# Expert mixtures on two alternating PSUM banks, expert products taken one by one, and a new order of steps

## The chip, the cores and the metric

The program runs on all 8 cores of one Trainium2 chip. Each core handles 2 of the 16 batches, and nothing is exchanged between cores. The time is the device time in microseconds (us) of the slowest core. TensorE is PE in the rows, VectorE is DVE, ScalarE is ACT, GpSimd is POOL and SyncE, whose queue carries every DMA, is SP.

## What is computed

A decoder of four layers is applied to x of shape 16 x 128 x 128 in float32, with 16 heads of width 8. Each of its 12 steps normalises x and adds its result to it. Cut to the steps that matter here:

```python
x = x + L0_attn; x = x + L0_xattn; x = x + L0_ffn     # rotary attention, retention, butterfly MLP
x = x + L1_attn; x = x + L1_xattn; x = x + L1_ffn     # filter and code, masked attention, linear mixture
x = x + L2_attn; x = x + L2_xattn; x = x + L2_ffn     # relative attention, relu attention, attention + linear mixture
x = x + L3_attn; x = x + L3_xattn; x = x + L3_ffn     # geodesic attention, single-head attention, MLP mixture

# a linear mixture: 8 experts of 128 x 128, two of them chosen for each token
out = sum(gate[:, e] * (x @ We[e].T + be[e]) for e in range(8))
# the MLP mixture: 8 experts with a hidden width of 512, two of them chosen for each token
for e in range(8):
    h = relu(x @ W1[e] + b1[e]); y = h @ W2[e] + b2[e]
    out = out + y * gate[:, e]                        # gate is 0 for an expert that is not chosen
```

Every expert is computed for every token; an expert that is not chosen has a gate of zero.

## The kernel before

Three lanes share a core: lanes 0 and 1 are its two batches (128 tokens each), and lane 2 runs 8 tokens of batch 0 through layer 0 only, because a number that the filter of layer 1 needs (`fractal`) is taken from them. Lane 1 leads and lane 0 follows.

Each engine has a class of stages whose methods are Python generators, one step for each `yield`. `interleave` (line 97) merges the generators of an engine by a string of digits in `ORDER` (line 62): each digit names the program whose next step is issued. In the string of TensorE, 0 to 2 are the lanes, 3 and 4 the butterfly stages of the weights, 5 the position table, 6 the fractal number, 7 the weights that are lifted (one product of 512 columns each), and 8 the fillers: 110 products of the identity matrix with itself (line 1707) that keep TensorE active where it would wait. An engine executes its steps strictly in this order, so a step that waits holds everything behind it on its engine. Cross-engine order is kept by semaphores.

PSUM has eight banks: `own0` to `own2` (one for each lane), and five in `core`, four of which hold the groups of attention scores; the fifth, `aside`, takes keys and values. `take_bank` (line 351) makes TensorE wait until the bank's last reader is done.

In a linear mixture (line 695) `linear_experts` (589) writes four experts of 128 columns into `own[u]`; VectorE adds them to x one after another (`add_linear_experts`, 973, by `add_expert`, 969); the second four go into the same bank, so they wait for `y_taken`. Then the gates are transposed (`gate_transpose`, 579), copied by ScalarE, multiplied with the biases of the experts (`gate_bias`, 584), and that product is added last. 

In the MLP mixture (757) `mlp_hidden` (596) makes one expert's four hidden planes in `own[u]`, ScalarE puts their ReLU into `pT` (1269), and the next expert of the lane waits for it. After four experts `mlp_out` (605) makes their four outputs in `own[u]`, 16 products, and VectorE adds the four (983). The second four follow in the same way, then the gates' transpose, the bias product and `last_result` (906), after which SP writes x out (`keep`, 1688).

In relative attention SP writes position scores to DRAM and reads them back shifted (`write` 1665, `read` 1675); SP's steps have an order string too. In geodesic attention ScalarE runs, for each lane, two `cosine_logs` (1300), then `angles` (1309) with another table of functions, and `kernel_values` (1322) with the first table again.

## Time and profile before

| what | value |
|---|---|
| median of 3 runs | 302.24 us (301.57 to 302.7) |
| the profiled execution, its own time | 304.59 us |
| its span, slowest core (1) | 302.8 us |
| spans of the 8 cores | 290.7 to 302.8 us |
| PE busy, weight loads | 244.5 us (81%), 171.0 us |
| DVE, ACT, POOL busy | 174.7, 115.5, 38.5 us |

The busy shares are averages over stages with different limits. In the chain that ended last PE has 51% of the span, DVE 22% and ACT 14%, so no engine limits the whole. The stages lie in time as follows on core 1: layer 0 to about 67 us, filter and code to 84, masked attention to 103, the linear mixture to 119, relative attention to 160, relu attention to 182, attention with the second linear mixture to 211, geodesic attention to 257, single-head attention to 263, and the MLP mixture to the end. Where lanes overlap the borders are lane 1's or lane 0's by a few us.

### The profile page before, as it was taken

To read this page: it belongs to the slowest core of one execution; us is meant where nothing else is said; L and a number is where in the kernel's file an instruction comes from. 1 tells how busy PE (TensorE), PEld (TensorE's weight loads), DVE (VectorE), ACT (ScalarE), POOL (GpSimd) and SP (SyncE) were. 2 spreads that over 40 slices of the span, in tenths; PEclk is the share of its full clock that TensorE was granted. 3 is DMA by queue.
4 is the path that set the end of the run, shared out by engine and by line. 5 is a ranking of instruction groups with operands and counts; after the bars stand their busy time and mean duration, and the time that the engine had idled before them with its cause. 6 is when DMAs were issued, how large, how long until landed. Compare 5 with 4: busy or idle time off the path is not lost.

```text
span 302.8 us, 4534 instructions; the slowest of 8 cores (290.7 to 302.8 us)
## 1 busy us (share of the span) xinstructions
PE 244.5 (81%) x1754; PEld 171.0 (56%) x1754; DVE 174.7 (58%) x503; ACT 115.5 (38%) x246; POOL 38.5 (13%) x70
## 2 busy tenths in 40 slices
PE   7588999787998979899399997986605267699898
PEld 6364689574444544546358564543103166599897
DVE  1568958757366775535674977987554626422112
ACT  1112442176513412331014253322399992251410
POOL 5315404012200000203002002100000000200000
PEclk9999999999999976999758999999555559999999
DMA  6999960000000000569700000000000000000000
GB/s 166 264 374 317 347 233 3 0 3 0 0 3 2 0 2 0 133 179 247 136 1 2 0 0 2 0 3 0 1 0 0 2 0 0 0 2 2 0 2 17
DMA packets 11319, 18.52 MB, mean 61 GB/s; under 512 B 561, under 2 KB 9793, under 8 KB 10657
## 3 DMA queue, kind: packets, MB, share of 16 engines
q1 hardware_dynamic: 11298, 18.23, 20.6%
q8 instruction: 14, 0.23, 0.3%
q14 instruction: 7, 0.06, 0.1%
HBM read 14.95 MB, written 3.28 MB: 60 GB/s over the span
## 4 chain that ended last, share of the span: by engine, by line
PE 51%; DVE 22%; ACT 14%; issue 5%; DMA 5%; POOL 2%; SPq 2%; POOLq 0%; DVEq 0%; ACTq 0%
PE core L441 5%; PE own L611 5%; PE own L1707 4%; PE own L601 4%; PE core L450 4%; PE own L468 3%; DVE x_all L970 3%; DVE hs L860 3%; DVE pT L861 3%; ACT L1450 3%; PE core L424 3%; DMA sx<-shift 2%; PE own L593 2%; DVE xn L804 2%; PE core L1720 2%
## 5 line engine op out<-in xcount | busy, mean ns | idle before, releaser
L1707 PE MATMUL own<-first 128*128 128x128 f32 x220 | 39.9, 318 | 0.0
L1707 PEld LDWEIGHTS own<-first 128*128 128x128 f32 x220 | 34.2, 225 | 8.6 <-issue 8.1
L1234 ACT ACTIVATE sx<-core 128x512 f32<-128x512 f32 (+1 forms) x44 | 23.8, 559 | 33.1 <-PE core L450 32.6
L1470 POOL TENSOR_TENSOR rs<-mv,minus_half 128x1 f32<-128x1 f32 (+1 forms) x27 | 14.8, 550 | 154.0 <-DVE mv L798 154.0
L970 DVE SCALAR_TENSOR_TENSOR x_all<-own,gate,x_all 128x128 f32<-128x128 f32 x48 | 16.8, 350 | 27.8 <-PE own L611 23.2
L450 PE MATMUL core<-first,pT 128*128 128x128 f32 x160 | 25.5, 294 | 7.8 <-DVE pT L882 5.0
L450 PEld LDWEIGHTS core<-first,pT 128*128 128x128 f32 x160 | 19.1, 149 | 14.3 <-DVE pT L861 6.2
L860 DVE TENSOR_REDUCE hs<-core 128x4 f32<-128x512 f32 (+1 forms) x36 | 22.5, 624 | 7.0 <-PE core L441 6.9
L441 PE MATMUL core<-kX,qk 32*128 32x512 f32 (+1 forms) x88 | 23.9, 666 | 2.1 <-ACT qk L1212 0.9
L468 PE MATMUL own<-sx,v 128*32 128x128 f32 (+1 forms) x416 | 20.9, 292 | 5.4 <-DVE v L1044 5.4
L861 DVE TENSOR_TENSOR pT<-core,hs 128x512 f32<-128x512 f32 (+1 forms) x36 | 22.8, 632 | 1.0
L468 PEld LDWEIGHTS own<-sx,v 128*32 128x32 f32 (+1 forms) x416 | 14.0, 117 | 12.2 <-DVE v L1044 5.9
L1189 ACT COPY xnT<-own 128x128 f32<-128x128 f32 (+1 forms) x24 | 6.1, 258 | 34.4 <-PE own L358 34.1
L804 DVE TENSOR_SCALAR xn<-x_all,mv,rs 128x128 f32<-128x128 f32 (+2 forms) x27 | 13.3, 496 | 8.6 <-POOL rs L1470 8.3
L1476 POOL TENSOR_TENSOR kX<-qk,first 128x512 f32<-128x512 f32 x10 | 11.4, 1141 | 54.0 <-ACT qk L1201 43.5
L601 PE MATMUL own<-xnT,later 128*128 128x128 f32 x128 | 15.6, 280 | 1.0 <-DVE x_all L970 0.8
L601 PEld LDWEIGHTS own<-xnT,later 128*128 128x128 f32 x128 | 14.9, 191 | 1.5 <-DVE x_all L970 1.0
L611 PE MATMUL own<-later,pT 128*128 128x128 f32 x128 | 14.7, 275 | 0.0
L1272 ACT ACTIVATE pT<-own 128x512 f32<-128x512 f32 x16 | 9.5, 596 | 13.3 <-PE own L601 13.3
L358 PE MATMUL own<-first,xn 128*128 128x128 f32 (+1 forms) x24 | 8.0, 341 | 8.1 <-DVE xn L804 6.3
L611 PEld LDWEIGHTS own<-later,pT 128*128 128x128 f32 x128 | 14.4, 191 | 0.0
L358 PEld LDWEIGHTS own<-first,xn 128*128 128x128 f32 (+1 forms) x24 | 3.5, 149 | 17.7 <-DVE xn L804 12.4
(261 smaller groups left out, 416.6 us busy)
## 6 DMA issues: line engine op xcount, KB each, us to landing
later<-in_later SPq DMA_DIRECT2D x1, 2404.5 KB, 21.6
later<-in_later SPq DMA_DIRECT2D x1, 2244.0 KB, 27.2
stages<-in_stages SPq DMA_DIRECT2D x2, 1024.0 KB, 13.1
later<-in_later SPq DMA_DIRECT2D x1, 2048.0 KB, 32.7
sx<-shift SPq DMA_DIRECT2D x8, 256.0 KB, 6.0
shift<-sx SPq DMA_DIRECT2D x4, 384.0 KB, 4.8
shift<-pT SPq DMA_DIRECT2D x4, 384.0 KB, 4.9
stages<-in_stages SPq DMA_DIRECT2D x2, 512.0 KB, 10.4
```

The costliest lines, as they stand in the source:

```text
L441: nc.tensor.matmul(by_head(out, PER_GROUP), qk[u][group_rows(g), 0:n], masked_keys(u)[group_rows(g)], start=mask is None, stop=True).then_ ...
L450: last = nc.tensor.transpose(out, rows, ident)
L468: last = nc.tensor.matmul(own[u][rows:rows + 32, t * 128:t * 128 + n], v32[u][0:n, pair, 2 * b:2 * b + 2, :], sx[u][0:n, h * 128:h * 128 + ...
L601: last = nc.tensor.matmul(plane(own[u], c), field("L3_ffn_W1")[:, a:a + 128], xnT[u][:, :], start=True, stop=True)
L611: last = nc.tensor.matmul(plane(own[u], i), plane(pT[u], i * 4 + c), field("L3_ffn_W2")[:, a:a + 128], start=(c == 0), stop=(c == 3))
L804: nc.vector.tensor_scalar(xn[u][0:n, at], x[:, at], mv[u][0:n, 0:1], rs[u][0:n, 1:2], ALU.subtract, ALU.mult)\
L860: yield from self.after(nc.vector.tensor_reduce(m, s, AX, ALU.max))
L861: nc.vector.tensor_tensor(group_heads(summed[u], g, n), s, per_head(m, n), ALU.subtract)\
L970: return nc.vector.scalar_tensor_tensor(out=self.x[u], in0=y, scalar=gate[u][:, e:e + 1], in1=self.x[u], op0=ALU.mult, op1=ALU.add)
L1234: nc.scalar.activation(group_heads(sx[u], g, n), group_heads(core, g, n), ACT.Exp, scale=HSCALE)\
L1470: nc.gpsimd.tensor_tensor(rs[u][0:n, 1:2], mv[u][0:n, 1:2], minus_half[0:n, :], ALU.pow).then_inc(rstd_ready[u], 1)
L1707: nc.tensor.matmul(filler_out[:, 0:128], ident, ident, start=True, stop=True)
```

## The change

- `mlp_hidden` writes to one of two banks of `core` for each lane (0 and 1 for lane 0, 2 and 3 for lane 1), alternating from expert to expert, and the hidden planes of experts 4 to 7 go into `sx`.
- `mlp_out` runs for one expert at a time on TensorE. Its semaphore for VectorE is still raised after each fourth expert.
- In the MLP mixture the gates are transposed and multiplied with the biases right after the first two hidden products, and VectorE adds that product first; the last four experts' sum is the result.
- In the linear mixtures the second four experts go into `aside`, so they no longer wait for the sums of the first four, and the gates' transpose waits only for those.
- The order strings of all five engines are new.

```diff
     "sync":
-        "21110010010",
+        "11001120001",
...
             def linear_experts(self, u, weight, b):
                 if b == 1:
-                    self.wait(y_taken[u])
-                nc.tensor.matmul(own[u][:, :], xnT[u][:, :], field(weight)[:, b * 512:b * 512 + 512],
-                                 start=True, stop=True).then_inc(h_psum[u], 1)
+                    self.take_bank(ASIDE, y_taken[u], 2)
+                nc.tensor.matmul(aside[:, :] if b == 1 else own[u][:, :], xnT[u][:, :],
+                                 field(weight)[:, b * 512:b * 512 + 512], start=True, stop=True).then_inc(h_psum[u], 1)
             def mlp_hidden(self, u, e):
-                self.wait(gate_taken[u] if e == 0 else y_taken[u] if e == FOUR else h_ready[u])
+                self.take_bank(2 * u + e % 2, h_ready[u], 1 if e == 0 else 2)
                 for c in range(4):
                     a = (e * 4 + c) * 128
-                    last = nc.tensor.matmul(plane(own[u], c), field("L3_ffn_W1")[:, a:a + 128], xnT[u][:, :],
+                    last = nc.tensor.matmul(plane(bank(2 * u + e % 2), c), field("L3_ffn_W1")[:, a:a + 128], xnT[u][:, :],
                                             start=True, stop=True)
-            def mlp_out(self, u, part):
-                self.pe.wait_ge(later_in[2], 16)
+            def mlp_out(self, u, e):
                 self.wait(h_ready[u])
-                for i in range(FOUR):
-                    for c in range(4):
...
+                if e % FOUR == 0:
+                    self.pe.wait_ge(later_in[2], 16)
+                    self.wait(y_taken[u])
+                for c in range(4):
...
+                if e % FOUR == FOUR - 1:
+                    last.then_inc(y_psum[u], 1)
...
             def mlp_mixture(self, u):
                 yield self.norm_transpose(u)
                 yield self.router(u, "L3_ffn_W_router")
-                for part in range(2):
-                    for e in range(part * FOUR, part * FOUR + FOUR):
-                        yield self.mlp_hidden(u, e)
-                    yield self.mlp_out(u, part)
-                yield self.gate_transpose(u)
+                self.wait(gate_taken[u])
+                yield self.mlp_hidden(u, 0)
+                yield self.mlp_hidden(u, 1)
+                yield self.early_gate_transpose(u)
                 yield self.gate_bias(u, "L3_ffn_b2")
+                for e in range(EXPERTS):
+                    yield self.mlp_out(u, e)
+                    if e + 2 < EXPERTS:
+                        yield self.mlp_hidden(u, e + 2)
```

Read with the names of the steps, the strings order these places anew (lane:step):

```
ACT, geodesic   before  1:logs 1:logs 1:angles 0:rows 1:kernel 0:logs 0:logs 0:angles 1:oT 0:kernel
                after   0:rows 1:logs 1:logs 0:logs 0:logs 0:angles 1:angles 1:kernel 0:kernel 1:oT
SP, relative    before  lifted row, 1:write 1:write 1:read, 0:write 0:write, 1:read, 0:read, keep 1, 0:read, keep 0
                after   1:write 1:write, 0:write 0:write, 1:read 1:read, lifted row, 0:read 0:read, keep 0, keep 1
PE, MLP start   before  1:E0, 0:norm, 0:router, 0:E0, 1:E1 ...
                after   1:E0 1:E1, 0:norm, 1:gates, 0:router, 1:bias, 0:E0 0:E1, 0:gates, 1:out0 ...
PE, MLP end     before  ... 1:out(4 to 7) 0:out(4 to 7) 1:gates 1:bias 0:gates 0:bias, 16 fillers in between and behind
                after   ... 0:out6 0:out7 1:out6 1:out7, 12 fillers behind
```

On VectorE, layer 0's normalisation of lane 0 now stands ahead of lane 1's rotation of keys and queries. Of the nine lifted products four more are issued before lane 2's butterfly product, and none is left among the steps of filter and code.

## Rows read from the trace of the kernel before

**Rows 1.** Spans and granted TensorE clock of two cores.

```profile
core 1: 302.8 us, clock 0.899
core 7: 300.7 us, clock 0.875
```

**Rows 2.** Chain that ended last, core 1, MLP mixture: start, us, what.

```profile
266.61 6.63 PE own L601 x56
288.81 7.22 PE own L611 x64
```

**Rows 3.** Timeline of the MLP mixture: start, us, engine, line, work, [idle before].

```profile
263.72 1.16 PE L601 MATMUL own<-xnT,later 128*128 128x128 f32 x8 [0.27 <-DVE gate L941]
266.54 6.70 PE L601 MATMUL own<-xnT,later 128*128 128x128 f32 x56
...
269.58 0.60 ACT L1272 ACTIVATE pT<-own 128x512 f32<-128x512 f32 x1 [0.35 <-PE own L601]
...
282.12 6.70 PE L601 MATMUL own<-xnT,later 128*128 128x128 f32 x56 [0.78 <-DVE x_all L970]
...
296.13 1.51 DVE L970 SCALAR_TENSOR_TENSOR x_all<-own,gate,x_all 128x128 f32<-128x128 f32 x4 [2.07 <-PE own L611]
...
297.69 0.27 PE L581 MATMUL own<-first,gate 128*8 128x128 f32 x1 [0.48 <-DVE x_all L970]
...
298.72 3.84 PE L1707 MATMUL own<-first 128*128 128x128 f32 x32
298.90 0.29 DVE L908 TENSOR_TENSOR x_all<-x_all,own 128x128 f32<-128x128 f32 x1 [1.07 <-PE own L587]
```

**Rows 4.** Waits of SP's queue at the end, core 1; landing of the output.

```profile
SPq L1527 <- PEq L1527: 1.8, 1, 1.8
```

```profile
DMA to landing us min/median/max: 1.6/1.6/1.6
```

**Rows 5.** Geodesic attention: table loads between 212 and 250 us, then the timeline.

```profile
L1450 ACT ACT_TABLE_LOAD x4 | 5.1, 1283 | 0.1
```

```profile
218.69 1.15 ACT L1305 ACTIVATE pT<-sx,first 128x1024 f32<-128x1024 f32 x1 [1.75 <-DVE sx L1022]
...
247.40 1.99 ACT L1331 ACTIVATE sx<-sx 128x1024 f32<-128x1024 f32 x2
```

**Rows 6.** Timeline behind geodesic attention, lane 0's values and its sum.

```profile
252.02 1.10 PE L468 MATMUL own<-sx,v 128*32 128x128 f32 x32 [0.83 <-DVE v L1044]
...
256.68 0.29 DVE L904 TENSOR_TENSOR x_all<-x_all,own 128x128 f32<-128x128 f32 x1 [0.19 <-PE own L366]
```

**Rows 7.** Timeline of layer 2's mixture, lane 0.

```profile
206.95 1.05 PE L593 MATMUL own<-later,xnT 128*128 128x512 f32 x2
...
209.67 0.27 PE L581 MATMUL own<-first,gate 128*8 128x128 f32 x1 [1.67 <-DVE x_all L970]
...
210.88 0.29 DVE L904 TENSOR_TENSOR x_all<-x_all,own 128x128 f32<-128x128 f32 x1 [0.25 <-PE own L587]
```

**Rows 8.** Timeline of relative attention: first sum, the wait for reads, SP's issues.

```profile
135.29 2.28 SPq L1672 DMA_DIRECT2D shift<-pT  x2
...
136.68 0.69 DVE L880 TENSOR_TENSOR pT<-core,sx 128x512 f32<-128x512 f32 x1 [1.46 <-PE core L441]
...
137.61 7.27 SPq L1684 DMA_DIRECT2D sx<-shift  x6
...
146.33 0.69 DVE L880 TENSOR_TENSOR pT<-core,sx 128x512 f32<-128x512 f32 x1 [5.38 <-DMA sx<-shift]
```

**Rows 9.** Stretches of core 1: window, length, busy of PE, PEld, DVE, ACT, POOL, clock, DMA.

```profile
144.00:148.00 4.00, 0.00 (x0) 0.00 (x0) 1.60 (x3) 0.00 (x0) 0.00 (x0) 0.86 1.15 223
148.00:152.00 4.00, 3.40 (x16) 2.75 (x18) 3.86 (x7) 0.88 (x2) 0.00 (x0) 0.50 0.16 28
...
266.00:302.00 36.00, 34.62 (x295) 33.66 (x296) 8.07 (x35) 10.30 (x20) 0.00 (x0) 1.00 0.02 5
```

**Rows 10.** Timeline of the start of layer 0 on VectorE.

```profile
12.43 3.87 DVE L804 TENSOR_SCALAR xn<-x_all,mv,rs 8x128 f32<-8x128 f32 x2
```

More of the change, by code:

```diff
@@ L577, in router, with early_gate_transpose @@
                                  start=True, stop=True).then_inc(gate_psum[u], 1)
+            def early_gate_transpose(self, u):
+                self.pe.wait_ge(gates_ready[u], 1)
+                nc.tensor.transpose(own[u][0:EXPERTS, 0:128], gate[u][:, 0:EXPERTS], ident)\
+                    .then_inc(attT_psum[u], 1)
             def gate_transpose(self, u):
@@ L699, in mixture @@
                 yield self.gate_bias(u, name + bias)
+                self.seen.next(y_taken[u])
             def linear_mixture(self, u):
@@ L946, in gates_start, with gates_finish @@
                 yield from self.after(nc.vector.max_index(gidx[u][:, :], top, logits))
-            def gates_finish(self, u, over_chosen):
+            def gates_finish(self, u, over_chosen, last=False):
                 self.seen.next(gate_max[u])
@@ L966, in gates_finish @@
                                                             op0=ALU.mult, op1=ALU.mult)
-                yield from self.after(chosen)
+                if last:
+                    chosen.then_inc(gates_ready[u], 1)
+                    yield
+                    self.dve.wait_ge(gates_ready[u], 1)
+                else:
+                    yield from self.after(chosen)
             def add_expert(self, u, y, e):
@@ L975, in add_linear_experts @@
                 for c in range(4):
-                    ins = self.add_expert(u, plane(own[u], c), 4 * b + c)
+                    ins = self.add_expert(u, plane(aside if b == 1 else own[u], c), 4 * b + c)
                     if c < 3:
@@ L988, in mlp_out, with add_gate_bias @@
                         yield from self.after(ins)
-                ins.then_inc(y_taken[u], 1)
+                if part == 1:
+                    ins.then_inc(x_done[u], 1)
+                    yield
+                else:
+                    ins.then_inc(y_taken[u], 1)
+                    yield
+                    self.wait(y_taken[u])
+            def add_gate_bias(self, u):
+                self.wait(y_psum[u])
+                nc.vector.tensor_tensor(self.x[u], self.x[u], own[u][:, 0:128], ALU.add).then_inc(y_taken[u], 1)
                 yield
@@ L1170, in mlp_mixture @@
                 yield from self.gates_start(u, "L3_ffn_b_router")
-                yield from self.gates_finish(u, True)
+                yield from self.gates_finish(u, True, last=True)
                 self.seen.next(h_ready[u], EXPERTS)
                 self.seen.next(h_psum[u], EXPERTS)
+                yield from self.add_gate_bias(u)
                 for part in range(2):
                     yield from self.mlp_out(u, part)
-                yield self.last_result(u)
         class ScalarStages:
@@ L1270, in mlp_hidden @@
                 self.wait(h_psum[u])
-                at = e % FOUR * 512
-                nc.scalar.activation(pT[u][:, at:at + 512], own[u][:, :], ACT.Relu).then_inc(h_ready[u], 1)
+                nc.scalar.activation(expert_hidden(u, e), bank(2 * u + e % 2), ACT.Relu).then_inc(h_ready[u], 1)
             def unit_squares(self, u):
@@ L1429, in mlp_mixture @@
                 yield self.gates(u)
-                for e in range(EXPERTS):
+                yield self.mlp_hidden(u, 0)
+                yield self.mlp_hidden(u, 1)
+                yield self.take_gates(u)
+                for e in range(2, EXPERTS):
                     yield self.mlp_hidden(u, e)
-                yield self.take_gates(u)
             def later_weights(self):
```

40 lines of the change are left out of this document (22 added, 18 removed).

## The prediction

> **What bounds the kernel now.** I read the spans of the cores first: core 1 is the slowest, with core 7 2.1 us behind it [rows 1], so what one core alone gains doesn't move the time. Next the chain that ended last, backwards from the end. Its last 30 us are products of the MLP mixture with nothing between them [rows 2], at the full clock [rows 9]. The timeline of that stretch shows what one product costs and where TensorE waits [rows 3], and the waits of SP's queue show what follows the last instruction that matters [rows 4]. Ahead of it the chain runs on ScalarE in geodesic attention, from the first log to the last exponential [rows 5], and then through the last lane's short steps [rows 6]. Further up it crosses a wait for the reads of the shifted position scores [rows 8]. So the limits are three: TensorE at the end, ScalarE before it, and latencies of lanes, with one DMA wait, in the middle.
>
> **The end.** Two banks for the hidden products should gain nothing by themselves: a ReLU takes 0.60 us [rows 3], an expert's hidden product takes 6.70 / 7 = 0.96 us, and with the other lane's product between them TensorE is never late for it. The edit matters because it frees `own[u]`, so that three small things move.
> (1) Inside the stage. From the eighth product's start at 266.54 to the last output at about 296.0 are 29.5 us. They hold 15 hidden products at 0.96 and 16 outputs at 7.22 / 8 = 0.90 [rows 2, 3], together 28.8, and 0.78 us of wait for the sums of four experts, which now lie beside TensorE's work. In the new order one more hidden product (1:E1) lies ahead of lane 0's first one, in the gap that ends at 266.54 (the first product ended at 264.88 [rows 3]). Against that, two transposes and two bias products come in, estimated at 0.3 to 0.9 us with the wait for lane 0's gates. 14 x 0.96 + 16 x 0.90 + 0.6 = 28.4: 1.1 us less. The new wait, the fifth output for the sums of the first four, holds all of TensorE's queue; the sums take 1.51 us [rows 3], and two hidden products of 1.9 us stand ahead of it, so it is covered by 0.3 us.
> (2) Behind the last output. The four sums end at 297.64; transpose, copy, bias product and last sum end at 299.19 [rows 3]. They go: 1.5 us less. The four sums themselves remain, since VectorE is told only after four experts: the change doesn't add an expert as soon as it is done.
> (3) Fillers. SP waits 1.8 us for TensorE behind the output's landing [rows 4], because 16 fillers (32 records, 3.84 us from 298.72 [rows 3]) run after the last bias product. Now 12 of them start at the last output and last 2.9 us, while sums and write take 1.51 + about 0.1 + 1.6 [rows 3, 4]. The write ends last, and the 1.8 us go.
> Sum of the end: -4.4 us, on every core alike.
>
> **Geodesic attention and the mixture ahead of it.** Between 212 and 250 us there are four table loads of 1.28 us [rows 5]: lane 1's angles and kernel, then lane 0's. The new order does all logs, then both angles, then both kernels, with two loads: -2.6 us of a ScalarE run that has hardly a gap from 218.69 to 249.39. The price is that lane 0's rows must be ready before lane 1's first log. Here the mixture of layer 2 helps. Lane 0's gates are transposed only after eight sums, with 1.67 us of idle TensorE ahead, and its last sum starts at 210.88, 1.21 us after that transpose [rows 7]; now the second four sums follow the first at once and the transpose is behind the fourth, so lane 0 gains this 1.2 and the 1.05 us of its second product with the hand-over, about 1.2, for which its second block of sums waits [rows 7], together 2.4. With both lanes' preparations in turn I place the first log 0 to 2 us earlier, and I take 1.6, and the end of the last exponential 4.2 earlier. A part is given back. Lane 1's values come only after its later kernel, and lane 0's value products (1.10 us at 252.02 [rows 6]) stand in TensorE's queue behind lane 1's output product, which waits for steps on VectorE and ScalarE. Lane 0's sum came 7.3 us after the last exponential's end (256.68 against 249.39 [rows 5, 6]); by the same durations in the new order it comes 10.5 to 11.5 after it. Net: -0.4 to -1.2, taken as -0.9. If nothing is given back it is -4.2; if the first log isn't earlier, +1.
>
> **Relative attention.** VectorE waits 5.38 us for a read [rows 8], as lane 1's second read is issued behind lane 0's writes, whose last waits for position scores. Now all four writes are issued first and then all reads; and the free bank in layer 1's mixture ends lane 0's mixture some us earlier, so its writes come earlier too. Lane 1's first read, which let the sum at 136.68 start [rows 8], moves behind lane 0's writes: by their issue of 2.28 us and landing I estimate 2 to 3.5 us later. The gain is 5.4 less this, bounded by 0 and 5.4; I take 2.5 on core 1, and 2.0 for the slowest, as the others' waits must fall as well.
>
> **Start and filter.** VectorE's normalisations of lanes 2 and 0 took 3.87 us [rows 10], where I estimate 0.7 for the two from short operations such as the 0.29 us sum of rows 3; they overlapped POOL's products. Moved ahead of lane 1's rotation, they are out of the way, and the scores start up to 3 us earlier. That an instruction of VectorE in a two-port mode is blocked for the whole length of one of GpSimd's is what the Trainium skill says (SBUF — State Buffer, Who interferes with whom); by that rule the start would gain all of the 3.2 us, and the trace agrees so far. Against it, four lifted products of about 1 us and one hidden product of lane 0 now lie ahead of lane 2's butterfly output, on which the fractal number hangs, and come back in part when filter and code has none. I take 0, with 2 us to either side.
>
> **The sum.** -4.4 - 0.9 - 2.0 + 0 = -7.3 us of core 1's span of 302.8: 295.5. The execution's own time was 304.59, 1.8 above its span and 2.35 above the median. Taken off the median, -7.3 gives 294.9 us.
>
> **Rivals.**
> *Only the end is gained.* What the middle gains is lost between the lanes, or another core becomes the slowest. Core 7 is only 2.1 us behind [rows 1]. For it: every lane hand-over in the new order was placed by guessed durations, mine too. Against: two table loads are gone for certain. 302.24 - 4.4 = 297.8, and up to 300.7.
> *More than forecast.* Nothing is given back behind the kernels (-4.2 in place of -0.9) and the whole read wait goes (-5.4 for -2.0): 294.9 - 3.3 - 3.4 = 288.2.
> *No change.* The end's 4.4 us are met by about as much lost in the middle: lane 0's rows hold ScalarE's first log by 2 us, and the start loses 2: 302.
> *Slower: the clock.* In 144 to 148 us TensorE had nothing to do, and in the next window the granted clock was 0.50, the 1.2 GHz level, with TensorE busy for 3.40 of 4 us [rows 9]. Counted in the order strings, the new order has 10 fillers where 23 lay between relative attention's scores and relu attention, one for five in relu attention, and 7 for 16 between the cosines and single-head attention. If the low level reaches into relu attention or to the MLP mixture, dense work there takes twice as long: a dense stretch of 15 us at the low level costs 7.5 us and eats the gain, and one of 20 us costs 10 and gives 302.24 - 7.3 + 10 = 304.9. It decides from about 15 us of added low clock in dense work. Against it: the last 36 us are dense, at 1.00 [rows 9], and more fillers lie in layer 1 and in front of the cosines.
> The Trainium skill (TensorE: Matmul & The Clock Gate, Part 1) says that the clock is set by how busy TensorE has lately been and falls to half when it idles. By that rule fewer fillers speak against this change; the trace agrees at 144 to 152 us [rows 9].
>
> **Chances and range.** Forecast, 292 to 297.5: 0.47. Only the end, 297.5 to 300.7: 0.22. More, below 292: 0.16. No change, 300.7 to 303.7: 0.08. Slower: 0.07. A measurement of this kernel tells about 0.5% (1.5 us) from no change. Faster is 0.47 + 0.22 + 0.16 = 0.85. For 8 in 10 the range takes in the second case to 300.5 and most of the third: 289.5 to 300.5.
>
> **What would show it.** The end: hidden and output products alternating with no wait over 0.5 us, no bias product behind the last output, and SP's last wait on its own write. If the fifth output waits, (1) is wrong. Geodesic: two loads instead of four, and the last exponential some 4 us nearer to the mixture's end; lane 0's sum 10.5 to 11.5 us after it. Relative: the wait for a read below 3 us, the first sum 2 to 3.5 us later. The clock: windows at 0.50 behind 165 us, or in the MLP mixture, would make the forecast wrong; so would a core other than those of rows 1 that waits for something new.

## The result: 3.7% slower, and the profile after

The changed kernel takes 314.37 us (311.68 to 319.97), the kernel before 302.03 us beside it: a ratio of 1.0369, 95% interval 1.0332 to 1.0406. The forecast was 294.9 us. The profiled execution took 311.68 us, its slowest core 309.9. (Some executions of either kernel have the cores of one die at a lower clock and run longer; the ratio is of the others alone, and so isn't 314.37 over 302.03.)

The spans and clocks of two cores of the changed kernel, against [rows 1]:

```profile
core 0: 309.9 us, clock 0.829
...
core 5: 297.0 us, clock 0.879
```

All cores have a lower mean clock than core 1 before (0.899), and the slowest has the lowest. To see where the time went I laid the same marks on the timelines of all 8 cores of every kernel. The table has medians of the 8 cores in us: the first copy of the filter's matrix (`circ`), from there to masked attention's first mask, to the first router of layer 1, to the first shift write, to the first shifted sum and to the norm's first step behind the last one, to layer 2's first linear product, to its last; from the first log to the last exponential; from there to the first hidden product of the MLP mixture, to its last output, to the end of the span.

| kernel | circ at | to mask | router | write | 1st sum | last sum | linear | its last | log to exp | hidden | output | end |
|---|---|---|---|---|---|---|---|---|---|---|---|---|
| before | 72.6 | 11.1 | 18.6 | 18.5 | 14.3 | 18.9 | 35.7 | 10.2 | 30.7 | 14.6 | 32.3 | 6.8 |
| after | 76.0 | 14.2 | 20.2 | 18.3 | 22.7 | 16.0 | 38.4 | 7.6 | 27.3 | 15.6 | 32.1 | 3.6 |

From layer 2's mixture on the changed kernel is faster, and nearly everything ahead of it is slower. The loads of tables and the ends of the two runs on ScalarE, core 0 (groups by line, then the timeline), with lane 0's sum, against [rows 5, 6]:

```profile
L1485 ACT ACT_TABLE_LOAD x2 | 2.6, 1283 | 0.0
```

```profile
231.21 1.15 ACT L1338 ACTIVATE pT<-sx,first 128x1024 f32<-128x1024 f32 x1 [0.33 <-DVE sx L1056]
...
256.56 1.99 ACT L1364 ACTIVATE sx<-sx 128x1024 f32<-128x1024 f32 x2
...
268.04 0.29 DVE L922 TENSOR_TENSOR x_all<-x_all,own 128x128 f32<-128x128 f32 x1
...
273.88 0.49 PE L652 MATMUL own<-pT,attT 128*128 128x128 f32 x2 [0.36 <-ACT attT L1282]
274.20 1.95 PE L612 MATMUL core<-xnT,later 128*128 128x128 f32 x16
275.99 0.61 PE L1742 MATMUL own<-first 128*128 128x128 f32 x4
276.58 0.33 PE L364 MATMUL own<-first,xn 128*128 128x128 f32 x1
...
278.32 1.95 PE L612 MATMUL core<-xnT,later 128*128 128x128 f32 x16
...
302.48 3.79 PE L624 MATMUL own<-later,sx 128*128 128x128 f32 x32
...
306.38 1.51 DVE L994 SCALAR_TENSOR_TENSOR x_all<-own,gate,x_all 128x128 f32<-128x128 f32 x4 [0.28 <-PE own L624]
```

Two loads are left of four, and the log-to-exponential run is 27.3 us long where it was 30.7. Behind the last output nothing stands but four sums: 306.27 to 309.9 are 3.6 us, before 6.8. In relative attention VectorE waits for a read nearly twice as long as in [rows 8], and ahead of it SP issues all four writes and then the eight reads, with only the lifted row between them. VectorE, then SP's queue:

```profile
155.01 0.69 DVE L898 TENSOR_TENSOR pT<-core,sx 128x512 f32<-128x512 f32 x1 [10.28 <-DMA sx<-shift]
...
144.80 1.30 SPq L1707 DMA_DIRECT2D shift<-pT  x2
146.21 4.72 SPq L1719 DMA_DIRECT2D sx<-shift  x4
150.97 0.48 SPq L1695 DMA_DIRECT2D later<-in_lifted  x1
151.55 4.52 SPq L1719 DMA_DIRECT2D sx<-shift  x4
```

The windows of core 0 (columns as in [rows 9]) show the clock. It is 0.80 in a window in which TensorE was busy for 2.25 of 4 us, ahead of the filter, and then stays at the lower level (1.2 GHz) into masked attention, up to 102 us. It is low again from 129 to 170 us, the whole of relative attention, and from 180 to 187. In the MLP mixture it is full, as before.

```profile
72.00:76.00 4.00, 2.25 (x11) 1.99 (x12) 2.67 (x11) 2.02 (x5) 1.30 (x2) 0.80 0.00 0
76.00:80.00 4.00, 4.00 (x16) 1.99 (x14) 0.96 (x3) 0.80 (x3) 0.16 (x1) 0.50 0.00 0
80.00:84.00 4.00, 4.00 (x14) 2.40 (x15) 1.47 (x5) 0.00 (x0) 0.00 (x0) 0.50 0.00 0
...
148.00:152.00 4.00, 0.00 (x0) 0.00 (x0) 0.00 (x0) 0.00 (x0) 1.01 (x1) 0.50 0.89 209
...
160.00:164.00 4.00, 4.00 (x12) 2.17 (x11) 3.90 (x7) 0.60 (x1) 0.00 (x0) 0.50 0.13 26
...
270.00:306.00 36.00, 35.07 (x292) 33.24 (x292) 10.73 (x50) 12.30 (x27) 1.10 (x2) 1.00 0.01 1
```

Two theories, then. By the order: each stretch loses by the order of its own steps. By the clock: orders that leave TensorE idle let its clock fall, and the dense work behind pays.

### The profile page after: what moved, and what is told of

It is laid out like the page before. It is cut to its first block, busy times and chain, and to the rows that moved or that the text cites. A ratio compares the mean times of both kernels' runs of the same rounds, so it can differ in the third digit from the quotient of the medians.

```text
span 309.9 us, 4534 instructions; the slowest of 8 cores (297.0 to 309.9 us)
## 1 busy us (share of the span) xinstructions
PE 254.6 (82%) x1754; PEld 177.8 (57%) x1754; DVE 174.3 (56%) x503; ACT 113.6 (37%) x244; POOL 38.7 (12%) x70
## 3 DMA queue, kind: packets, MB, share of 16 engines
q1 hardware_dynamic: 11298, 18.23, 20.6%
## 4 chain that ended last, share of the span: by engine, by line
PE 59%; DVE 17%; ACT 12%; DMA 5%; issue 2%; SPq 2%; POOL 1%; DVEq 0%; ACTq 0%
PE core L447 8%; PE own L1742 7%; PE core L456 7%; PE own L624 5%; PE core L612 5%; PE own L474 4%; PE core L430 4%; DMA bias_rest<-in_biases 3%; DVE x_all L994 2%; PE core L1755 2%; DMA sx<-shift 2%; PE core L1762 2%; DVE pT L879 2%; PE own L364 2%; DVE hs L878 2%
## 5 line engine op out<-in xcount | busy, mean ns | idle before, releaser
L1742 PE MATMUL own<-first 128*128 128x128 f32 x220 | 43.5, 326 | 0.0
L456 PE MATMUL core<-first,pT 128*128 128x128 f32 x160 | 29.5, 326 | 14.5 <-DVE pT L900 9.6
L1268 ACT ACTIVATE sx<-core 128x512 f32<-128x512 f32 (+1 forms) x44 | 23.5, 559 | 36.5 <-PE core L456 36.0
L456 PEld LDWEIGHTS core<-first,pT 128*128 128x128 f32 x160 | 22.7, 168 | 21.0 <-DVE pT L900 9.9
L447 PE MATMUL core<-kX,qk 32*128 32x512 f32 (+1 forms) x88 | 29.7, 752 | 2.7 <-POOL kX L1511 1.8
L878 DVE TENSOR_REDUCE hs<-core 128x4 f32<-128x512 f32 (+1 forms) x36 | 22.5, 625 | 13.9 <-PE core L447 13.9
L474 PEld LDWEIGHTS own<-sx,v 128*32 128x32 f32 (+1 forms) x416 | 14.0, 114 | 26.3 <-DVE v L1078 20.2
L994 DVE SCALAR_TENSOR_TENSOR x_all<-own,gate,x_all 128x128 f32<-128x128 f32 x32 | 11.1, 349 | 17.1 <-PE own L624 16.3
L1223 ACT COPY xnT<-own 128x128 f32<-128x128 f32 (+1 forms) x24 | 6.1, 257 | 36.1 <-PE own L364 36.0
L612 PE MATMUL core<-xnT,later 128*128 128x128 f32 x128 | 16.5, 276 | 0.0
L612 PEld LDWEIGHTS core<-xnT,later 128*128 128x128 f32 x128 | 15.3, 192 | 0.1
L430 PE MATMUL core<-rel,qvT 32*128 32x512 f32 x32 | 14.3, 1011 | 0.0
L447 PEld LDWEIGHTS core<-kX,qk 32*128 32x128 f32 (+1 forms) x88 | 8.2, 213 | 9.0 <-issue 3.7
L898 DVE TENSOR_TENSOR pT<-core,sx 128x512 f32<-128x512 f32 x8 | 5.5, 688 | 12.4 <-DMA sx<-shift 10.3
L1074 DVE TENSOR_REDUCE hs<-sx 128x8 f32<-128x1024 f32 x4 | 4.9, 1216 | 12.3 <-ACT sx L1364 12.3
```

The lines of the kernel that those rows point to most:

```text
L430: nc.tensor.matmul(bank(b), qvT[u][group_rows(g), later:later + SEQ], head_positions(later)[group_rows(g), :], start=True, stop=True)\
L447: nc.tensor.matmul(by_head(out, PER_GROUP), qk[u][group_rows(g), 0:n], masked_keys(u)[group_rows(g)], start=mask is None, stop=True).then_ ...
L456: last = nc.tensor.transpose(out, rows, ident)
L474: last = nc.tensor.matmul(own[u][rows:rows + 32, t * 128:t * 128 + n], v32[u][0:n, pair, 2 * b:2 * b + 2, :], sx[u][0:n, h * 128:h * 128 + ...
L612: last = nc.tensor.matmul(plane(bank(2 * u + e % 2), c), field("L3_ffn_W1")[:, a:a + 128], xnT[u][:, :], start=True, stop=True)
L878: yield from self.after(nc.vector.tensor_reduce(m, s, AX, ALU.max))
```

## The experiments

All runs have the code of the changed kernel. What differs is the order: for each engine the steps up to a stage are taken from one order string and the steps that are left from the other. Fillers go with the string they come from, and `FILLERS` is set to their number. A diff of the strings would fill pages, so most edits are given by stage. Ratios are to the kernel before, of the same chip and hour.

### Which stretch loses

```diff
-every stage in the changed order, 110 fillers
+end_only:       all stages as before, MLP mixture changed; 105 fillers
+from_update:    up to relative attention as before, changed from relu attention on; 109
+front_only:     changed up to layer 1's mixture, then as before, MLP mixture changed; 131
+relative_only:  relative attention (with SP's order) and MLP mixture changed, all else as before; 80
```

> The changed kernel's code and its order from the first step of the mixture of MLPs on; every step ahead of that in the order of before. Theory of the stages (each stretch gains or loses by its own order and the parts add up): the last mixture keeps its gain, 302.0 less 3.3 behind the last output and 1.1 inside it, 297.6. Rival, the loss is in the last mixture's code (the bank that alternates, the wait for the gate bias): 302 or above, and the stretch from first hidden layer to last output no shorter than before's 32.3 us.

Measured: 295.16 us, ratio 0.9738 (0.9656 to 0.9819). The rival falls: from hidden product to output it is 32.1 us, and 3.6 to the end. It gains 8.2 us on the kernel before (303.39 us beside it), where I expected 4.4. The marks name 5.3 of them: 3.2 behind the last output, 1.0 in layer 2's mixture (10.2 to 9.2 us), whose second product no longer waits for the sums, and 1.1 in layer 1's (18.5 to 17.4). The rest has no place of its own in the marks, and stays unexplained.

> The order of before up to the attention behind the relative one, that of the changed kernel from there on. My forecast on record for these stages (table loads of the geodesic attention -2.6, first log 1.6 earlier, give-back, end -4.4): 297. What the trace after shows: first log to last exponential 3.3 us less, second linear mixture to first log 2 us less, but 4 to 6 us more ahead of that on cores whose clock was low from 175 to 190 us. If those belong to this order: 297 to 299; if they only follow from the stages ahead: 293 to 295.

Measured: 294.55 us, ratio 0.9714 (0.9647 to 0.9781), faster than both kernels. On end_only it gains only 0.6 us, which is not clear of noise. The loss on the way to layer 2's mixture isn't of this order: that stretch takes 35.9 us here.

> The order of the changed kernel up to the relative attention (layer 0, filter and code, masked attention, first linear mixture) and in the last mixture; between them that of before. Theory of the stages: against the kernel with the last mixture alone it is later by what the first shift write is later in the changed kernel, 8 us (cores' 117.7 to 122.8 became 123.7 to 132.3 us), so 305 to 306, and the clock of TensorE falls to its lower level from about 75 us on some cores as in the changed kernel. Rival, the loss is made in the relative attention and the front is only shifted by slow cores: 298 to 300.

Measured: 308.93 us, ratio 1.0169 (1.0092 to 1.0247), 13.8 more than end_only. On five cores filter and code took 9.5 us, less than before; on cores 1, 3 and 4 they took 15 us and masked attention 19.5 to 25. The loss is in part one of the slowest core: in the profiled executions the median core's span is 297.8 us against 292.3, the slowest one's 305.2 against 292.9.

> The order of the changed kernel in the relative attention (with the order in which the shift is written and read) and in the last mixture alone; the rest is that of before. Theory of the order: the stretch from first shift write to first shifted sum grows from 14 to 17.6 us to 20 or more since the second lane's writes stand ahead of the first lane's second read, and the sums take less, net +3: 300 to 301. Theory of the clock: with 25 fillers fewer, TensorE is at its lower level from 125 to 160 us on all cores and the two attentions there cost another 3 to 5 us: 303 to 305. My forecast on record (-2): 296.

Measured: 307.90 us (304.05 to 309.06, no interval), 12.7 more than end_only. So front and relative attention each cost, taken alone, about as much as the whole change.

### The front: clock, lifts, bias rows

The program is the same on all cores of front_only, but their clocks part. Windows of core 4, then of core 6:

```profile
72.00:75.00 3.00, 0.99 (x8) 0.88 (x8) 2.61 (x12) 1.31 (x4) 1.04 (x1) 1.00 0.00 0
75.00:78.00 3.00, 2.77 (x12) 1.88 (x12) 1.08 (x4) 1.15 (x4) 0.55 (x1) 0.51 0.00 0
...
72.00:75.00 3.00, 1.30 (x9) 1.11 (x9) 2.23 (x11) 1.94 (x5) 0.57 (x2) 1.00 0.00 0
75.00:78.00 3.00, 2.68 (x16) 1.56 (x16) 0.96 (x3) 0.88 (x4) 0.45 (x1) 1.00 0.00 0
```

Core 4's clock fell, core 6's did not. In front of the filter TensorE of core 4 waits for the norm of lane 1:

```profile
74.12 0.33 PE L364 MATMUL own<-first,xn 128*128 128x128 f32 x1 [2.01 <-DVE xn L822]
```

Fillers were then put into that gap.

```diff
 # TensorE's order, lane:step
-0:keys,values            1:norm  fractal
+0:keys,values 8 fillers  1:norm  fractal 2 fillers     (front_fewer)
+0:keys,values 24 fillers 1:norm 10 fillers  fractal    (front_filled)
```

> The run front_only with 34 fillers more on TensorE, 24 in the gap of 2 us ahead of the filter's normed tokens at about 72 us and 10 behind them. Theory of the clock: no core's clock falls at 75 us, the stretch from the filter's matrix to the first router is 28 us on every core instead of 28 on five and 34 to 40 on three, and 308.9 becomes 298 to 301. Theory of the order: 307 to 310, with the clock low on some cores or not.

Measured: 304.36 us, ratio 1.0054 (1.002 to 1.0089). The clock held on all eight cores (9.2 and 18.6 us), but the matrix came at 81.6 us: the fillers were more than the gap. One row of core 4:

```profile
71.37 6.02 PE L1742 MATMUL own<-first 128*128 128x128 f32 x52
```

52 records are 26 fillers, 0.23 us each, where the gap in front_only was 2 us.

> The run front_only with 10 fillers more, 8 in the gap of 2 us ahead of the filter's normed tokens and 2 behind the filter's last side product: front_filled had 34 of 0.24 us each and paid 6 us for them. Theory of the clock: the matrix is ready at 75.5 to 76.5 us, the clock stays up on most cores behind it, and 308.9 becomes 300 to 304. Rival, the clock needs the many fillers: cores with low clock at 75 to 95 us as in front_only, 306 to 309.

Measured: 302.13 us (300.57 to 307.92). Ten fillers give back 6.8 of the 13.8 us (6.2 when each is taken against its own kernel before), a size without an interval. At 75 us the clock holds on all cores; core 7 alone falls for 3 us at 81, and three cores again at about 100. Filter and code take 9.5 us on all but core 7 (11.0), masked attention 18.6 to 20.2. So the clock, and not the length of the order's steps, made nearly half of the front's loss. The other half, 7.0 us over end_only, isn't settled. Two parts are seen: the matrix comes 3.2 us later (75.9 against 72.7), and from the write to the first sum it is 17.2 us for 14.5. But the median core's span is only 2.8 us longer, and the slowest one's 8.6 (301.5 against 292.9).

> The run from_update with the order of the changed kernel in the filter and the code too (the seven lifts that the order of before has between their steps stand in one row ahead of them). Looked for: a kernel better than both. Theory: from the filter's matrix to the masked attention 11.1 becomes 9.5 us since no lift and no copy of one stands in the chain, and the row of lifts hides under VectorE's chain: 294.6 becomes 293. Rival: the row of lifts (7 times 0.5 us on TensorE, as much on ScalarE) delays the matrix by 2 us or the clock falls behind it: 295 to 299.

```diff
 # TensorE's order, lane:step, in the run from_update
-1:ctx 0:out 1:keys ... 0:ctx lift2 lift3 filler ... 1:filter lift4 1:latent lift5 ... 0:side lift8
+lift2 to lift8, 1:ctx 1:keys ... 0:ctx ... 1:filter filler 1:latent ... 6 fillers
```

Measured: 308.21 us, ratio 1.0204 (1.0136 to 1.0271), 13.7 more than from_update. Both things that the rival named happened: the matrix came late, at 79.2 us, and the clock fell behind it on five cores. But the time lies far beyond its 295 to 299, as the matrix lost 7 us and not 2.

> The run from_update with one step of VectorE moved: the first cast of the bias rows stands ahead of the first lane's first score reduction, as in the changed kernel, instead of behind both lanes' rotations. Theory: this step, waiting for the biases' DMA, is the whole 3 us by which the filter's matrix comes later in the changed kernel: 72 becomes 75 us and 294.6 becomes 297 to 298. Rival: the wait is 1 us there (the gap and the cast in the trace after), the other 2 us come from the six lifts of weights that stand ahead of the last growing stage: matrix at 73, time 295 to 296.

```diff
 # VectorE, first 26 steps; 8 is the bias rows
-11021021120111111101028800
+11021021120811111110102800
```

Measured: 294.07 us, ratio 0.9715 (0.9645 to 0.9784), no different from from_update. The wait was made, of 1.2 to 2.2 us on five cores; core 4's row:

```profile
14.46 0.63 DVE L1852 CAST bias_bf<-bias_rest 96x896 bf16<-96x896 f32 x1 [1.92 <-DMA bias_rest<-in_biases]
```

It cost nothing in the end (matrix at 72.4 us, in from_update 71.9). The theory that this wait delays the matrix falls. The rival's 1 us isn't seen clear of noise, and what it says of the lifts this run can't test.

> The changed kernel's code; its order up to the filter (layer 0 and what runs beside it, all nine lifts of weights ahead of the context's keys), that of before from the filter to the relative attention, that of the changed kernel behind it: the run from_update with another start. Theory: this start alone costs the 3 us of the filter's matrix (72.4 becomes 75.4 us), and with the lifts gone from between the filter's steps TensorE is idle there, the clock falls on some cores and 294.6 becomes 302 to 308. Rival: the start costs its 3 us only, 297 to 298.

Measured: 301.65 us, ratio 0.9977 (0.995 to 1.0005), 7.1 more than from_update. Matrix at 75.3 us, and low clock on all eight cores, on core 2 from 72 to 89 us, on the others from 74 to 102: filter and code take 12.4 us and masked attention 23.5, where from_update has 11.1 and 18.6.

> The run start_only with seven of the nine lifts (their products on TensorE and their copies on ScalarE) put back between the steps of filter and code, and the second behind the hidden layer of layer 0; all else is that of start_only. Theory of the lifts: they make both the late matrix and the low clock; matrix at 73, time 295 to 297. Rival: the 3 us are of another step of the start, matrix still at 75.5, but the clock holds: 297 to 299.

```diff
 # TensorE's order, lane:step, in the run start_only
-up6 lift0 to lift5, up7, 2:norm ... 2:out, lift6, 1:out ... fractal, lift7, 1:ctx, lift8 ... 1:filter 1:latent ...
+up6 lift0, up7, 2:norm ... 1:hidden, lift1 ... 0:ctx, lift2 lift3 ... 1:filter, lift4, 1:latent, lift5 ...
```

Measured: 300.54 us, ratio 0.9927 (0.9892 to 0.9961). Half of each theory came true. With products between the filter's steps masked attention is back at 18.6 us on all cores; but the matrix comes at 78.9 us, not 73. TensorE of core 4 shows why it isn't the lifts; the product that transposes the last growing stage (L1780, in from_update L1781), in start_only, start_lifts_back and from_update:

```profile
52.65 5.31 PE L1826 MATMUL core<-later,lift 128*128 128x512 f32 x12
57.80 0.62 PE L1780 MATMUL core<-first,w_up 128*128 128x128 f32 x4
...
59.37 2.92 PE L539 MATMUL own<-xnT,up_mine 128*128 128x8 f32 x24
```

```profile
57.85 0.66 PE L1780 MATMUL core<-first,w_up 128*128 128x128 f32 x4 [4.09 <-DVE w_up L1865]
...
59.50 5.46 PE L539 MATMUL own<-xnT,up_mine 128*128 128x8 f32 x24
```

```profile
53.54 0.66 PE L1781 MATMUL core<-first,w_up 128*128 128x128 f32 x4
```

The six lifts in a row filled a wait of 4 us that was there anyway, for VectorE's growing stages. In the new order the shrinking stages run first and the growing ones later by 4 us, and everything of layer 0's MLP hangs on the last of these. That this order makes the 3 us is read from the rows; putting it back alone wasn't tried. And the idle wait had its own price: the 24 hidden products behind it took 5.46 us, and 2.92 in start_only, behind the lifts. The clock was low there, which explains the matrix at 78.9 us where start_only has 75.3.

### Relative attention: SP's order, TensorE's order, clock

> The run relative_only with the order of before for the shift's writes and reads on SP's queue alone (the first lane's first read ahead of the second lane's writes). Theory of SP's order: the stretch from first write to first shifted sum falls from 22.7 us to 16 to 18, and 307.9 becomes 301 to 303. Theory of the clock: the read comes earlier by 2 to 3 us at most, TensorE stays at its lower level from 115 us on, 305 to 307.

```diff
 # SP: 2 is the lifted row, then write, write, read, read, keep of each lane
-"21100110001"
+"21110010001"
```

Measured: 304.61 us, ratio 1.0074 (1.0025 to 1.0122). The first sum comes 6.2 us earlier (22.7 to 16.5), yet the time falls by 3.3 us only: the sums then take 20.6 us for 18.3.

> The run relative_only with the first half of that attention (up to the content scores; the first lane's projection ahead of the second half of the other lane's linear mixture, position scores and their copies, 20 fillers) in the order of before; the changed order of SP's writes and reads and of the sums stays. Theory of TensorE's order: the first write comes back from 21.0 to 17.4 us behind the first router, with the clock up from 115 us as in end_only, and 307.9 becomes 300 to 303; what is left over end_only (295.2) is SP's order. Rival, the loss is made behind the first write: write 3.6 us earlier, time 305 to 308.

```diff
 # TensorE's order, lane:step (VectorE and ScalarE to match)
-0:linear1 0:gates 1:norm 0:bias 1:projections, 2 fillers, 0:norm 1:positions ...
+1:norm, filler, 1:projections 0:linear1 1:positions ... 6 fillers, 0:norm ...
```

Measured: 304.72 us (303.04 to 305.94, no interval), between what the theory and the rival have. The first write is back at 17.5 us behind the router, on every core, where relative_only has 3.6 us more. Not all of that is order: this run also has 12 fillers more, and its clock is full again at 115 us, where relative_only's stays low. At full clock the stretch takes 18.1 us in the changed kernel (cores 0 to 3 and 7) and 15.9 in the order of before (core 7 of end_only, cores 0 and 6 of from_update). So about 2.3 us are the order's, and the rest goes with the clock. The first sum isn't earlier: 22.5 us behind the write.

> The run write_first with SP's order of before too, so that only the sums of the scores and what stands behind them are in the changed kernel's order. Theory: all of the relative attention's loss is ahead of the first shifted sum; 295 to 297, as end_only. Rival: the changed order of the sums, with 10 fillers where before had 23, lets the clock fall in the next attention: 299 to 302.

Measured: 298.34 us, ratio 0.9849 (0.9743 to 0.9955), between the theory's 295 to 297 and the rival's 299 to 302. Side by side on core 0, write_first and then this run: VectorE (in write_first first the copies of the other lane's two scores, then the leading lane's first shifted sum), then SP's queue.

```profile
127.31 1.29 DVE L885 COPY sx<-core 128x512 f32<-128x512 f32 x2 [4.43 <-PE core L429]
...
130.58 0.69 DVE L885 COPY pT<-core 128x512 f32<-128x512 f32 x1 [0.17 <-PE core L429]
...
141.42 0.69 DVE L897 TENSOR_TENSOR pT<-core,sx 128x512 f32<-128x512 f32 x1 [10.14 <-DMA sx<-shift]
...
128.67 1.25 SPq L1706 DMA_DIRECT2D shift<-sx  x2
131.35 2.13 SPq L1706 DMA_DIRECT2D shift<-pT  x2
133.58 10.43 SPq L1718 DMA_DIRECT2D sx<-shift  x8
```

```profile
134.46 0.69 DVE L897 TENSOR_TENSOR pT<-core,sx 128x512 f32<-128x512 f32 x1 [3.07 <-PE core L446]
...
127.58 1.27 SPq L1718 DMA_DIRECT2D sx<-shift  x2
128.95 1.27 SPq L1706 DMA_DIRECT2D shift<-sx  x2
131.46 2.33 SPq L1706 DMA_DIRECT2D shift<-pT  x2
```

The read that the leading lane needs is issued at 127.58 us or at 133.58, 6.0 us later. Of these 3.4 are the issue of the other lane's two writes, and 2.6 the waits of these writes for the copies of that lane's scores, which end at 128.60 and 131.27. So the price is the issue and the other lane's lag. By these runs SP's order costs 6.4 us (304.7 against 298.3), the order and the fillers ahead of the write 6.3 (304.6 against 298.3), and what is left of the changed stage 3.1 (298.3 against 295.2). These are prices within such pairs and not parts of a sum: together they exceed the 12.7, 298.34 is known to 1.1% only, and SP's order cost 3.3 where the rest of the stage was changed as well. The next attention too is longer here than in end_only, 39.9 us for 36.1, and has its clock low for some 20 us.

> The run relative_only with 126 fillers more on TensorE: 12 at the end of the linear mixture, 34 around the position scores, 80 in the gap of 9 us in which it waits for the first read. Nothing else. Theory of the clock: the granted clock comes back between 115 and 130 us as it does with the order of before, the position scores and both attentions go at full speed, 307.9 becomes 298 to 301. Theory of the order (the second lane's writes stand ahead of the first lane's read, the clock is low because TensorE waits and not the other way round): 306 to 310, the fillers change nothing or cost a few us.

Measured: 310.90 us, ratio 1.0226 (1.017 to 1.0282), though the clock held on all cores. The 80 fillers last some 19 us, in a gap of 9: the run measures the fillers, not the clock. Inconclusive, but for one point: at full clock the stretch to layer 2's mixture takes 37.1 us where relative_only needs 39.9.

> The run relative_sync_back with the 38 fillers that the order of before has in this attention put back, by gaps (14 behind the position scores of either lane, 17 in the wait for the read). Theory of the clock: the next attention falls from 39.9 to 36.5 us, the clock is up from 130 us on, and 304.6 becomes 300 to 302. Theory of the order: 304 to 306; the fillers replace one delay by another, and what is left over the run end_only (3.6 us ahead of the first write, 2 behind it) is the order of TensorE and VectorE.

Measured: 310.26 us, ratio 1.0193 (1.006 to 1.0326): the same number of fillers as before had, and 5.6 us worse than without. The expectation of both theories missed. What the run shows is in its cores. Core 1 (span 293.8 us) and core 4 (305.9 us):

```profile
116.00:120.00 4.00, 3.82 (x17) 1.85 (x18) 1.42 (x3) 1.72 (x4) 0.04 (x1) 1.00 0.00 0
120.00:124.00 4.00, 4.00 (x25) 2.57 (x23) 1.38 (x2) 1.77 (x6) 1.04 (x1) 1.00 0.53 126
124.00:128.00 4.00, 4.00 (x17) 1.42 (x16) 1.31 (x3) 1.76 (x3) 0.00 (x0) 1.00 0.89 248
...
116.00:120.00 4.00, 2.85 (x19) 1.70 (x17) 1.25 (x2) 1.42 (x5) 1.56 (x2) 0.98 0.00 0
120.00:124.00 4.00, 4.00 (x14) 2.24 (x11) 1.29 (x2) 1.88 (x6) 0.55 (x1) 0.50 0.07 17
124.00:128.00 4.00, 4.00 (x10) 1.63 (x9) 0.69 (x1) 1.32 (x4) 0.49 (x1) 0.50 0.73 179
```

Cores 1, 5 and 7 kept the clock and ended at 293.7 to 296.3 us (end_only's cores at 287.7 to 292.9); on cores 0, 2, 4 and 6 it fell between 118 and 122 us, and they ended at 304.1 to 306.6. Core 4 was less busy than core 1 just before its clock fell. From the router to the last sum it is 63.1 us on core 4 and 54.0 on core 1: in one program, in one execution, the clock of this stretch is worth about 9 us, and the time is that of the slowest core. Core 3 fits neither group: it kept the clock until 149 us, had its matrix some 4 us later than cores 1 and 7, and ended at 304.0. Why the clock fell on some cores with the fillers back isn't settled.

> The reverse: the run end_only (order of before except in the last mixture) with the 38 fillers of the relative attention taken out, nothing put in another order. Theory of the clock: the granted clock stays at its lower level from about 110 us on into the next attention, 295.2 becomes 300 to 306. Theory of the order: fillers stand only where TensorE waits anyway, 294 to 296.

Measured: 299.49 us, ratio 0.9896 (0.9805 to 0.9986), 4.3 more than end_only and just below the 300 to 306 of the theory of the clock. The clock was low from 122 to 155 us or later on all cores, and from 110 to 117 on six: some 40 us in place of about 20. The write-to-sum stretch grows from 14.5 to 16.3 us only. That low clock costs less with the order of before than with the new one is a reading from here; no pair of runs changes the clock alone in both.

### In the changed kernel itself

> The changed kernel with ten fillers more on TensorE, 8 in the gap ahead of the filter's normed tokens, 2 behind the filter's last side product (as in front_fewer, which gained 6.8 us by them). Theory of the clock: the clock holds from 75 to 105 us, and 314.4 becomes 306 to 308. Rival, the relative attention's low clock hides or eats the gain: 311 to 315.

Measured: 309.31 us, 5.1 less, but from 304.67 to 324.47 and without an interval: filter and code are back at 9.5 us on five cores, and the clock is full there at 75 us. On cores 0, 1 and 2 they took 11.0, with the clock low from 80 to 84 us.

> The run whole_ten_fillers with the order of before on SP's queue too (the first lane's first read ahead of the second lane's writes). From relative_sync_back, which gained 3.3 us by that: 303 to 304. Rival: the sums of the scores and the next attention take it back, 306 to 308.

Measured: 308.66 us, ratio 1.0215 (1.015 to 1.028). The rival holds in kind, at a time just above its 306 to 308. The first sum comes 2.4 us earlier than without (19.0 to 16.6), but the sums take 20.2 us for 14.8 and the next attention 44.2 for 36.4, with the clock low to 165 us or so and on four cores again from 167 to 188. What the other kernels gain by SP's order isn't gained here.

## Why the prediction was wrong

**The end, part (2) and (3): right.** Forecast 3.3 us behind the last output, measured 3.2. **Part (1): right too, though the table seems to say otherwise.** 1.1 us forecast, and the table has 32.3 to 32.1. But its mark has moved: lane 1's first hidden product now follows lane 0's values product by 0.32 us, as above, where before it followed by 1.20. The values product in the kernel before, core 1:

```profile
262.51 0.49 PE L638 MATMUL own<-pT,attT 128*128 128x128 f32 x2 [0.35 <-ACT attT L1248]
```

From this product to the last output the medians fall from 33.5 to 32.4 us, the 1.1 forecast. The second product of lane 1 did lie in the gap, as I put it: it ended at 276.15, and lane 0's tokens could only be transposed at 276.58, when VectorE had them. (The product at 266.54 in [rows 3], which I called the eighth hidden one, is the second.) Lane 0's first one stands 4.1 us behind lane 1's (278.32 less 274.20), before 2.8; 0.9 of the 1.3 is lane 1's product being earlier. From lane 0's first one to the last output it is 27.95 us, less than my 28.4. The fifth output found its sums done, and hidden and output products alternate without a wait, as forecast.

**Geodesic attention and the mixture ahead: right in kind, too small.** -0.9 us forecast. From layer 2's first product to lane 0's values product the medians fall by 3.1 us (64.5 to 61.4), and to the first hidden product by 3.9, of which 0.9 is the moved mark. The last exponential comes 4.8 us earlier where I had 4.2. The first log gives 1.5 of that, and the run 3.4 and not 2.6, as two copies of some 0.36 us left it along with the two loads. The term that I mis-sized is the give-back: lane 0's sum came 9.4 to 9.6 us behind the last exponential, before 7.3 to 8.0, so that 1.9 us were given back and not 3.3. In the whole kernel's time little of it is seen: from_update, which has this change too, is 0.6 us ahead of end_only.

**Relative attention, -2.0: wrong in sign.** The failed step is the price of the first read, "by their issue of 2.28 us and landing I estimate 2 to 3.5 us later". It measured 8.4 us in the medians (14.3 to 22.7), and in the pairs of runs that change SP's order alone 7.6 (14.9 to 22.5), 6.2 (16.5 to 22.7) and 2.4 (16.6 to 19.0). I priced one row of 2.28 us of issue. On core 0 of write_first the two writes ahead of the read are 3.4 us of issue, and 2.6 more went by in which they waited for the lagging lane's position scores and copies. The sums are shorter afterwards (18.9 to 16.0), as the wait of 5.38 us is gone, but that gives back 2.9 only. The free bank in layer 1's mixture let lane 0's second half stand ahead of lane 1's projection, which I had counted as a gain: with the other stages as before the first write came 3.6 us later, of which about 2.3 are the order's and the rest goes with the clock. In the table it doesn't show (18.5 and 18.3), as the kernel before has the wait for the bank in this stretch.

**Start and filter, 0 with 2 to either side: wrong.** 3.4 us are lost up to the matrix, as the rows of start_lifts_back suggest by the order of growing and shrinking stages, which I had not looked at. The gain that I expected of the moved normalisations, for which I cited the Trainium skill (SBUF — State Buffer, Who interferes with whom), is smaller than I had it. The 3.87 us of [rows 10] were core 1's alone; on the seven other cores of that execution the two took 1.38, here on core 4:

```profile
12.26 1.38 DVE L804 TENSOR_SCALAR xn<-x_all,mv,rs 8x128 f32<-8x128 f32 x2
```

Over the eleven runs whose start has the order of before, the two took 3.8 to 4.0 us on 25 of 88 cores, with the matrix at 74.8 us in the median, against 72.1 on the 63 others. So it is worth 2.7 us, but only on the cores that it strikes. In the changed order it struck none, and yet the matrix came at 76.0 us: the loss was larger. And bias_early shows that 2 us of waiting at this place don't reach the end.

**The clock, chance 0.07: the rival that came true, for another reason.** I counted fillers, and overlooked that the seven lifted products between the steps of filter and code kept TensorE active too; I had them as cost only ("come back in part when filter and code has none"). Their leaving let the clock fall at 75 us, and the runs price this at 6.8 us (front_fewer, without an interval), of 13.8 for the front. My bound for it, 15 us of added low clock in dense work, was met on most cores: those of start_only were low for some 27 us and lost 6.3 in filter, code and masked attention (12.4 + 23.5 for 11.1 + 18.6). For the relative attention I named the fewer fillers and the stretch behind, and expected the clock low behind 165 us; it was low from 122 to 142 us on, by core. The Trainium skill (TensorE: Matmul & The Clock Gate, Part 1) says that the clock is set by how busy TensorE has lately been; the pairs of cores above agree, as TensorE of the core that fell had been busy for 0.99 of 3 us against 1.30 (front_only), and for 2.85 of 4 against 3.82 (relative_refilled). I gave that rule too little weight. I also took one core's trace for the bound: with eight cores and one slowest, a loss that strikes three of them is a loss of the whole kernel.

The parts don't add up exactly: end_only, with 13.8 for the front, 12.7 for relative attention and 0.6 off behind it, would be 321 us, and it is 314. I read this as stages that were low already and couldn't fall again; no run shows it by itself.

## What to carry to other kernels

When an order is changed, list every product that leaves a sparse stretch, useful ones as well as fillers; they hold the clock there, and here ten fillers at one place gave back nearly 7 us. A wait that is moved behind another lane's steps costs that lane's lag as well as the steps' length. And test an order stage by stage: here a gain of 8 us in the last stages was buried under two earlier ones that lost about 13 us each when changed alone.

## What the runs showed of the hardware that I had not expected

The clock's fall is a matter of small differences: in one execution of one program some cores fall and others don't, and their spans differ by 12 us (relative_refilled, cores 1 and 4, 293.8 and 305.9), 9 of them in this stretch. A filler took 0.23 us at the full clock (26 in 6.02 us), so that filling a gap by guess (34 for 2 us) moved the matrix by 6 us. And low clock didn't cost in proportion: some 20 us more of it with the order of before cost 4.3 us (end_unfilled against end_only), and 27 us cost 6.3 (start_only). That VectorE and the reads set the pace in relative attention, and not TensorE, would explain it, but is a reading. And the blocked normalisations of [rows 10] came and went between cores of one program, on 25 of 88.
